# A grouped expert product with a seven-product output stage: the SyncE queue's loads are put in another order, and weight copies move to it from ScalarE

## The chip, the cores and the metric

The kernel runs on one core of a Trainium2 chip. The time is device microseconds of one execution; the kernel before takes 1514.25 us (median of 3 runs, 1511.62 to 1517.31). The engines are TensorE (PE), VectorE (DVE), ScalarE (ACT), GpSimd (POOL) and SyncE (SP); SP does nothing but wait, compute addresses and issue DMAs.

## The reference

128 samples of 64 tokens by 1024, each with an expert number 0 to 15. Each sample goes through its expert's 1024x1024 matrix, then through a feed-forward with eight low-rank parts, and is added to itself:

```python
def _L0_cond_ref(x, adapter_ids, weight):
    w = weight[adapter_ids]
    return jnp.einsum('bsi,boi->bso', x, w)

def _L0_ffn_ref(x, lora_A, lora_B, W, bias, lora_weights):
    h = jnp.einsum('bsd,nrd->nbsr', x, lora_A)
    coef = (SCALE * lora_weights)[:, None, None]
    lora_out = jnp.einsum('nbsr,nor->bso', h, lora_B * coef)
    base = jnp.einsum('bsd,od->bso', x, W) + bias
    return base + lora_out
x = x + _L0_ffn_ref(_L0_cond_ref(x, itok_B_0_15, L0_cond_weight), ...)
```

All in float32. The kernel splits each operand into a high part that TensorE takes as it is and a low rest, and adds three products (high by high, high by low, low by high).

## The kernel before

**First stage, the slots.** The samples are sorted by expert into 72 slots of two samples (128 tokens). For each slot the x rows are loaded into one of four buffers `x_raw` (POOL issues these DMAs), DVE transposes them (`x_turned`), ACT rounds them to the high part, DVE subtracts to get the low part (`x_ready`), PE multiplies with the expert's matrix (`tile_done`), ACT copies the result from PSUM to `stage` and issues its store to the DRAM scratch `y_scr` (`stored`). Expert matrices come in through `w_raw`, issued by SP whenever a slot opens a new expert (`load_next_expert`), and are turned, rounded and split by DVE and ACT. The last "expert" is `weff`, the low-rank parts folded into the base matrix; its transposed form is the right-hand side of the second stage.

**Combined weights.** The second stage computes a two-by-two block product with seven products instead of eight (`A11, A12, S2, S4, S1, S3, A22`). It needs four combined blocks of `weff` (T1 to T4). DVE makes them in 16 pieces during the first stage, and POOL stores them to the scratch tensors `comb_hi` and `comb_lo` (`piece_free` counts this). At the end of the first stage they are copied back: T2 by eight DMAs of 256 KB into the half of `w_hi`/`w_lo` of the last matrix that is no longer needed (`first_comb`, needed by product S2), and T1, T3, T4 by two DMAs of 3072 KB beside it (`other_combs`, into the place of the expert before the last, so only after the last slot is done; needed by S1, S3, A22). In the kernel before, ACT issues all ten and the load of the bias (`load_first_comb` and L702, L703).

**Second stage, 32 pairs.** A pair is two tiles, that is four samples. For pair p:

- SP loads the intermediate rows from `y_scr` into `y_raw`, which is two of the four `x_raw` buffers: two calls of `load_y`, each with eight DMAs of 64 KB (L330). Below this is Y(p). Its buffer is free when pair p-2 was turned (`y_turned`).
- SP loads the residual x rows of the four samples into `out_rows[q]`, q = p mod 2: `load_rest`, four DMAs of 256 KB (L340). This is R(p). Its buffer is free when the result of pair p-2 has been stored (`out_stored[q]`).
- DVE transposes Y(p) into four blocks (`turn_pair`, L971), adds them to the three sums (L977 to L982), ACT rounds the seven operands (L675), DVE subtracts for the low parts (`split_op`, L988).
- PE runs the seven products, twelve multiplies each (L1212, L1214, L1217).
- POOL adds the bias to R (`add_bias`, L495) and adds the common sums (`add_rows`, L499). DVE adds the other products from PSUM to the rows (`take`, L998; `take_common`, L1007).
- ACT issues the store of the result, four DMAs of 256 KB (`store_out`, L716). This is S(p).

DVE's `out_step(p)` begins with waiting for Y(p+1) and turning pair p+1, then takes the products of pair p, with the splits of pair p+1 between them. In PE's order for the first two pairs, pair 0 and then pair 1 run A11, A12, S2, S4, and after that pair 0 and pair 1 run S1, S3, A22. Each engine works through its own instructions strictly in written order; SP too, so a load behind a wait goes out after it.

**SP's order around the seam and in the loop.** After the last expert loads: `load_y` of the tiles 0 and 1 (Y(0)), R(0), the tiles 2 and 3 (Y(1)), R(1), Y(2), and then the loop with Y(3), R(2), Y(4), R(3), and so on. S(0) of the loop is the store that starts at 838.56, S(6) the one at 970.75.

Of the kernel before, what the change touches and what calls it, by code (L numbers as in the profile page):

```python
# [23 lines left out]
def grouped_adaln_ffn_kernel(nc, x, ids, w, lora_a, lora_b, base_w, bias, lora_weights, out):  # L24
# [36 lines left out]
    with ctx:  # L61
# [232 lines left out]
        def _(sp):  # L294
# [16 lines left out]
            def load_y(t, group, u):  # L311
# [7 lines left out]
                          for p in range(2)]  # L319
                if isinstance(group, int) and group == 0:  # L320
                    sp.wait_ge(x_turned, 2 * (t + SLOTS) - (2 * RING - 2))
                elif u % 2 == 0:
                    sp.wait_ge(y_turned, group * 8 + (4 * (u // 2) - 4))
                for p in range(2):
                    sp.wait_ge(stored[p], stores[p])

# [6 lines left out]
            def load_rest(p, q, free=None, count=0):  # L333

                samples = [entry(sp, order_sample, 4 * p + s, SAMPLES - 1) for s in range(4)]
                if free is not None:

                    sp.wait_ge(free, count)
# [40 lines left out]
            for u in range(AHEAD):  # L379
                if u < 2:  # L380
                    load_y(u, 0, u)
                load_next_expert(SLOTS - AHEAD + u)
            ranks = entry(sp, n_ranks, 0, EXPERTS)
            load_rest(0, 0, w_ready, sp.snap(ranks * CHUNKS + CHUNKS))
            for u in range(2, RING):
                load_y(u, 0, u)
# [4 lines left out]
            def load_pair(g, q):  # L391
                for h in range(2):
                    load_y(g * RING + (2 * q + h), g, 2 * q + h)

            load_pair(1, 0)
            with sp.Fori(0, PAIRS // 2 - 2) as g:
                load_pair(g + 1, 1)
                load_rest(g * 2 + 2, 0, out_stored[0], sp.snap(g * 64 + 64))
                load_pair(g + 2, 0)
                load_rest(g * 2 + 3, 1, out_stored[1], sp.snap(g * 64 + 64))  # L400
            load_pair(PAIRS // 2 - 1, 1)
            for q in range(2):
                load_rest(PAIRS - 2 + q, q, out_stored[q], 64 * PAIRS // 2 - 64)
# [123 lines left out]
        def _(act):  # L527
# [149 lines left out]
            ranks = entry(act, n_ranks, 0, EXPERTS)  # L677
            par = act.snap(ranks % 2)
            other = act.snap((ranks + 1) % 2)

            def load_first_comb():

                act.wait_ge(piece_free, PIECES + 1)
                act.wait_ge(w_ready, ranks * CHUNKS + CHUNKS)
                for comb, held in ((comb_hi, w_hi), (comb_lo, w_lo)):
# [565 lines left out]
```

## Time and profile before

| | |
|---|---|
| median of 3 runs | 1514.25 us |
| profiled execution | 1517.31 us |
| its span | 1515.5 us |
| PE busy | 1419.2 us, 94% of the span |
| DVE, ACT, POOL busy | 1023.2, 475.4, 676.5 us |
| DMA | 279.01 MB, 184 GB/s on average |
| first stage | to about 781 us |
| second stage | 789 us to the end |
| wait of POOL for R in the second stage | 75.9 us in 30 waits |
| wait of PE for ACT's rounding in the second stage | 50.5 us in 29 waits |

The span is the time between the first and the last instruction; the execution's own time is 1.8 us longer. A busy PE is not a PE at its peak: where other engines set the pace it waits 1.5 to 2 us in each step. The share of busy time is an average over two stages with different limits, so each part of the change is read in its own stretch.

### The profile page before, as it was taken

What the parts mean: (1) busy time and instruction counts of PE and PEld (TensorE: products, weight loads), DVE (VectorE), ACT (ScalarE), POOL (GpSimd) and SP (SyncE); (2) the same over time, 40 slices, a digit from 0 to 9 for tenths busy, and PEclk for the clock granted to TensorE, in tenths of its full rate; (3) what the DMA queues carried; (4) which work ended last, traced back from release to release, by engine and by line L of the source; (5) the groups of instructions that cost most, each with busy time, mean ns of one, the idle gap of its engine ahead of it and who ended that gap; (6) DMA issues with size and microseconds to landing.
All of it is one profiled execution on the core that took longest, in us unless ns stands there. A gap on an engine that the chain in (4) does not pass through costs nothing.

```text
span 1515.5 us, 33017 instructions
## 1 busy us (share of the span) xinstructions
PE 1419.2 (94%) x5882; PEld 1111.2 (73%) x5883; DVE 1023.2 (68%) x1580; ACT 475.4 (31%) x681; POOL 676.5 (45%) x875
## 2 busy tenths in 40 slices
PE   8999899999999999999986999999999999999996
PEld 4887678888887887877865767667667777777774
DVE  8866877687878686688824655765665576567554
ACT  5343444444444354344421211221221122122111
POOL 4365445555443654656002444345434534543453
PEclk9999999999999999999999999999999999999998
DMA  8967567677776676688588555655555565556544
GB/s 264 306 198 242 170 200 211 219 232 224 214 216 189 193 234 216 190 250 259 184 206 252 136 137 135 156 135 137 150 151 139 131 155 140 135 145 153 138 111 111
DMA packets 177327, 279.01 MB, mean 184 GB/s; under 512 B 33280, under 2 KB 145408, under 8 KB 169088
## 3 DMA queue, kind: packets, MB, share of 16 engines
q1 hardware_dynamic: 124576, 137.96, 34.9%
q10 hardware_dynamic: 27680, 82.33, 17.4%
q0 software_dynamic: 25024, 58.24, 12.5%
q14 instruction: 35, 0.29, 0.1%
q8 instruction: 12, 0.20, 0.1%
HBM read 194.51 MB, written 83.89 MB: 184 GB/s over the span
## 4 chain that ended last, share of the span: by engine, by line
issue 27%; DVE 19%; PE 19%; POOL 16%; ACTq 6%; ACT 5%; DVEq 2%; DMA 2%; SPq 2%; POOLq 2%
POOL rows_by L499 9%; PE ps L1099 6%; PE ps L1103 6%; PE ps L1106 6%; DVE op_lo L988 5%; POOL rows_by L495 5%; DVE w_lo L824 4%; ACTq L716 3%; DVE rows_by L759 2%; ACT op_hi L675 2%; DVE x_turn L855 2%; DVE block L971 2%; ACT w_hi L540 2%; DMA w_place<-in_L_cond_weight_dram 1%; ACTq L271 1%
## 5 line engine op out<-in xcount | busy, mean ns | idle before, releaser
L283 POOL DMA_DIRECT2D x_raws<-in_x_dram x560 | 299.7, 535 | 332.9 <-issue 163.4
L1212 PE MATMUL ps<-w_hi,op_hi 128*128 x896 | 256.3, 408 | 59.5 <-ACT op_hi L675 50.5
L499 POOL TENSOR_TENSOR rows_by<-rows_by,common 128x512 f32<-128x512 f32 x128 | 163.1, 1285 | 324.7 <-DVE op_lo L988 303.6
L998 DVE TENSOR_TENSOR rows_by<-ps,rows_by 128x512 f32<-128x512 f32 x160 | 107.0, 686 | 269.5 <-POOL rows_by L499 245.9
L1099 PE MATMUL ps<-w_hi,x_both 128*128 (+1 forms) x976 | 251.5, 399 | 12.4 <-issue 8.1
L1212 PEld LDWEIGHTS ps<-w_hi,op_hi 128*128 128x128 f32 x896 | 165.8, 190 | 123.0 <-issue 88.2
L1217 PE MATMUL ps<-w_hi,op_lo 128*128 x896 | 251.1, 403 | 2.7 <-DVE op_lo L988 2.7
L1214 PE MATMUL ps<-w_lo,op_hi 128*128 x896 | 251.4, 403 | 0.0
L1103 PE MATMUL ps<-w_hi,x_both 128*128 (+1 forms) x976 | 249.9, 397 | 0.0
L1106 PE MATMUL ps<-w_lo,x_both 128*128 (+1 forms) x976 | 247.4, 394 | 0.0
L1099 PEld LDWEIGHTS ps<-w_hi,x_both 128*128 128x128 f32 x976 | 184.1, 189 | 60.5 <-issue 15.2
L1103 PEld LDWEIGHTS ps<-w_hi,x_both 128*128 128x128 f32 x976 | 185.2, 190 | 45.8
L1106 PEld LDWEIGHTS ps<-w_lo,x_both 128*128 128x128 f32 x976 | 182.8, 187 | 44.9
L495 POOL TENSOR_TENSOR rows_by<-rows_by,bias_sb 128x1024 f32<-128x1024 f32 x64 | 152.8, 2388 | 137.2 <-DMA rows_by<-in_x_dram 75.9
L540 ACT ACTIVATE w_hi<-rows_by 128x1024 f32 (+1 forms) x136 | 144.3, 1062 | 196.7 <-DVE rows_by L759 195.9
L1217 PEld LDWEIGHTS ps<-w_hi,op_lo 128*128 128x128 f32 x896 | 172.0, 192 | 46.3 <-DVE op_lo L988 3.1
L1214 PEld LDWEIGHTS ps<-w_lo,op_hi 128*128 128x128 f32 x896 | 171.1, 191 | 42.5
L709 ACT ACTIVATE common<-ps 128x512 f32<-128x512 f32 x32 | 19.1, 597 | 565.7 <-PE ps L1217 427.3
L759 DVE STREAM_TRANSPOSE rows_by<-w_place 128x1024 f32<-128x1024 f32 x132 | 162.4, 1239 | 28.4 <-issue 14.9
L824 DVE TENSOR_TENSOR w_lo<-rows_by,w_hi 128x1024 f32 (+1 forms) x136 | 162.7, 1196 | 9.4 <-ACT w_hi L540 9.3
L988 DVE TENSOR_TENSOR op_lo<-block,op_hi 128x512 fp32r<-128x512 f32 x224 | 139.5, 693 | 22.1 <-ACT op_hi L675 22.1
L855 DVE STREAM_TRANSPOSE x_turn<-x_raws 128x256 f32<-128x256 f32 x288 | 102.4, 414 | 49.7 <-issue 32.2
(123 smaller groups left out, 897.2 us busy)
## 6 DMA issues: line engine op xcount, KB each, us to landing
w_place<-in_L_cond_weight_dram SPq DMA_DIRECT2D x480, 128.0 KB, 4.2
y_scr<-rows_by ACTq DMA_DIRECT2D x72, 512.0 KB, 4.9
x_raws<-in_x_dram POOLq DMA_DIRECT2D x560, 64.0 KB, 3.4
x_raws<-y_scr SPq DMA_DIRECT2D x512, 64.0 KB, 2.4
rows_by<-in_x_dram SPq DMA_DIRECT2D x128, 256.0 KB, 4.5
out_dram<-rows_by ACTq DMA_DIRECT2D x128, 256.0 KB, 4.1
weff<-fold_sb POOLq DMA_DIRECT2D x8, 512.0 KB, 10.9
piece_raw<-weff POOLq DMA_DIRECT2D x64, 64.0 KB, 4.1
```

The lines of the kernel that those rows point to most:

```text
L283: eng.dma_start(x_raw[b][BLK * q:BLK * (q + 1), 2 * h:2 * h + 2, :], rows[:, :, q * SEG:(q + 1) * SEG]).then_inc(loaded, 16)
L495: nc.gpsimd.tensor_tensor(out_rows[q][:, m, :], out_rows[q][:, m, :], bias_sb[:, :], ALU.add).then_inc(rest_biased, 1)
L499: nc.gpsimd.tensor_tensor(rows, rows, common[q][i][:, :], ALU.add).then_inc(common_added, 1)
L759: nc.vector.transpose(w_turn[c % TURN][:, :, :].rearrange("p t (m j) -> p m t j", j=BLK), raw.rearrange("p m (t i) -> p m t i", i=BLK)).th ...
L824: tt(lo, w_turn[c % TURN][:, :, :], hi, ALU.subtract).then_inc(w_ready, 1)
L988: tt(op_lo[q][i][:, :, :], block[q][i][:, :, :], op_hi[q][i][:, :, :], ALU.subtract).then_inc(op_ready, 1)
L1099: mm(ps[b][:, cols], x_hi[b][:, t, :], hi[t], start=t == 0, stop=False)
L1103: mm(ps[b][:, cols], x_lo[b][:, t, :], hi[t], start=False, stop=False)
L1106: last = mm(ps[b][:, cols], x_hi[b][:, t, :], lo[t], start=False, stop=t == KT - 1)
L1212: mm(bank[i], op_hi[q][i][:, t, :], hi[t], start=t == 0, stop=False)
L1214: mm(bank[i], op_hi[q][i][:, t, :], lo[t], start=False, stop=False)
L1217: last = mm(bank[i], op_lo[q][i][:, t, :], hi[t], start=False, stop=t == KH - 1)
```

## The change

Four things are changed, all in the order of SP's instructions and in what ACT issues at the seam.

1. SP's loop over pairs begins with Y(2) and not Y(3): the load of Y(2) ahead of the loop is gone, and in the loop Y(p), R(p) follow each other for the same p. The last R loads, which stood behind the loop, are now in it.
2. The load of tiles 2 and 3 (Y(1)) comes ahead of R(0).
3. The eight copies of T2 and the load of the bias are issued by SP instead of ACT: the copies after Y(1) and ahead of R(0), the bias after R(0). The 3072 KB copy into `w_hi` is issued by SP after a wait for the last slot, ahead of R(1); the one into `w_lo` stays with ACT, right behind the store of the last slot.
4. Inside `load_y` the wait for `stored` stands ahead of the wait for the buffer and not behind it.

```diff
+                for p in range(2):
+                    sp.wait_ge(stored[p], stores[p])
                 if isinstance(group, int) and group == 0:
                     sp.wait_ge(x_turned, 2 * (t + SLOTS) - (2 * RING - 2))
                 elif u % 2 == 0:
                     sp.wait_ge(y_turned, group * 8 + (4 * (u // 2) - 4))
-                for p in range(2):
-                    sp.wait_ge(stored[p], stores[p])
...
             for u in range(AHEAD):
-                if u < 2:
-                    load_y(u, 0, u)
+                load_y(u, 0, u)
                 load_next_expert(SLOTS - AHEAD + u)
+            load_y(AHEAD, 0, AHEAD)
+
             ranks = entry(sp, n_ranks, 0, EXPERTS)
-            load_rest(0, 0, w_ready, sp.snap(ranks * CHUNKS + CHUNKS))
-            for u in range(2, RING):
-                load_y(u, 0, u)
+            par = sp.snap(ranks % 2)
+            other = sp.snap((ranks + 1) % 2)
+
+            sp.wait_ge(w_ready, ranks * CHUNKS + CHUNKS)
+            sp.wait_ge(piece_free, PIECES + 1)
+            for comb, held in ((comb_hi, w_hi), (comb_lo, w_lo)):
+                for c in range(CHUNKS // 2):
+                    sp.dma_start(held[:, bass.ds(par, 1), CHUNKS // 2 + c, 0:KH, :].rearrange("p a t m -> p (a t) m").bitcast(f32),
+                                 comb[c * 4:(c + 1) * 4, :, T2 * P:(T2 + 1) * P].rearrange("g p f -> p g f")).then_inc(first_comb, 16)
+            load_rest(0, 0)
+
+            sp.wait_ge(x_ready, 2 * SLOTS)
+            sp.dma_start(bias_sb[:, :], bias.rearrange("(a n) -> a n", a=1).to_broadcast([P, D])).then_inc(bias_loaded, 16)
+
+            sp.wait_ge(tile_done, SLOTS)
+            sp.dma_start(beside(w_hi, other).bitcast(f32), comb_hi[:, :, P:HALF].rearrange("g p f -> p g f")).then_inc(other_combs, 16)
             for b in range(2):
                 sp.wait_ge(stored[b], 16 * (SLOTS // 2))
             load_rest(1, 1)
 
-            def load_pair(g, q):
-                for h in range(2):
-                    load_y(g * RING + (2 * q + h), g, 2 * q + h)
-
-            load_pair(1, 0)
-            with sp.Fori(0, PAIRS // 2 - 2) as g:
-                load_pair(g + 1, 1)
-                load_rest(g * 2 + 2, 0, out_stored[0], sp.snap(g * 64 + 64))
-                load_pair(g + 2, 0)
-                load_rest(g * 2 + 3, 1, out_stored[1], sp.snap(g * 64 + 64))
-            load_pair(PAIRS // 2 - 1, 1)
-            for q in range(2):
-                load_rest(PAIRS - 2 + q, q, out_stored[q], 64 * PAIRS // 2 - 64)
+            def out_step(g, q, last):
+                if not last:
+                    for h in range(2):
+                        load_y(g * RING + (RING + 2 * q + h), g + 1, 2 * q + h)
+                    load_rest(g * 2 + (q + 2), q, g * 64 + 64)
+
+            with sp.Fori(0, PAIRS // 2 - 1) as g:
+                for q in range(2):
+                    out_step(g, q, False)
...
             for u in range(RING):
                 slot = SLOTS - RING + u
...
                 if u == RING - 1:
-                    load_first_comb()
                     for i in (A11, A12, S2, S4, S1):
                         round_op(0, 0, i)
                 move_y(slot, u, slot // RING)
-            for comb, held in ((comb_hi, w_hi), (comb_lo, w_lo)):
-                act.dma_start(beside(held, other).bitcast(f32), comb[:, :, P:HALF].rearrange("g p f -> p g f")).then_inc(other_combs, 16)
+            other = act.snap((entry(act, n_ranks, 0, EXPERTS) + 1) % 2)
+            act.wait_ge(piece_free, PIECES + 1)
+            act.dma_start(beside(w_lo, other).bitcast(f32), comb_lo[:, :, P:HALF].rearrange("g p f -> p g f")).then_inc(other_combs, 16)
             for i in (S3, A22):
                 round_op(0, 0, i)
```

SP's queue of before, from the second half of Y(2) over the start of the loop (L396) to the load of R(2). `x_raws<-y_scr` is one DMA of a Y, `rows_by<-in_x_dram` one of an R, `order_tab` the table of positions:

```order
L330 ISA [waits stored1,stored0]
L330 DMA x_raws<-y_scr 32x2x256
...
L396 UNCONDITIONAL_BRANCH
...
L325 ISA [waits y_turned]
L330 ISA [waits stored1,stored0]
L330 DMA x_raws<-y_scr 32x2x256
...
L340 ISA [waits out_stored0]
L340 DMA rows_by<-in_x_dram 32x2048
```

The same place in the changed kernel, from the end of R(1) over the start of the loop (L411) to R(2):

```order
L340 DMA rows_by<-in_x_dram 32x2048
L411 UNCONDITIONAL_BRANCH
...
L326 ISA [waits stored1,stored0]
L330 ISA [waits y_turned]
L330 DMA x_raws<-y_scr 32x2x256
...
L340 ISA [waits out_stored0]
L340 DMA rows_by<-in_x_dram 32x2048
```

Before, one Y stands ahead of the loop and a second one in it ahead of R(2); after, only the one in the loop. Inside the loop the kinds of instructions alternate as before, but the Y behind each R is that of the next pair and no longer of the one after it.

ACT's queue of before at the seam, from the copies of T2 to the rounding of pair 0 and the copy from PSUM of the last slot (L574); `w_hi<-comb_hi 128x4x128` is one of the eight copies:

```order
L684 ISA [waits piece_free]
L687 ISA [waits w_ready]
L687 DMA w_hi<-comb_hi 128x4x128
...
L690 DMA bias_sb<-in_L_ffn_bias_dram 128x1024 [waits x_ready]
L675 ACTIVATE op_hi_0_96<-block_0_68 128x512 [waits y_turned]
...
L574 ACTIVATE rows_by<-ps 128x1024 [waits stored1,tile_done]
L569 DMA y_scr<-rows_by 128x1024 [waits moved]
L703 ISA
L703 DMA w_hi<-comb_hi 128x16x384
```

And SP's queue of the changed kernel there, where these copies now stand behind the last DMA of Y(1):

```order
L330 DMA x_raws<-y_scr 32x2x256
...
L392 ISA [waits piece_free,w_ready]
L392 DMA w_hi<-comb_hi 128x4x128
...
L340 DMA rows_by<-in_x_dram 32x2048
L397 DMA bias_sb<-in_L_ffn_bias_dram 128x1024 [waits x_ready]
L400 ISA [waits tile_done]
L400 DMA w_hi<-comb_hi 128x16x384
L271 TENSOR_LOAD order_tab [waits stored1,stored0]
```

ACT keeps the rounding of pair 0, the last slot's copy and store, and one copy of 3072 KB behind them; ten of its issues have gone to SP.

## Rows read from the trace of the kernel before

**Rows 1.** The page's busy line: busy us, share of the span, instructions.
```profile
PE 1419.2 (94%) x5882; PEld 1111.2 (73%) x5883; DVE 1023.2 (68%) x1580; ACT 475.4 (31%) x681; POOL 676.5 (45%) x875
```
**Rows 2.** Waits, 860 to 1478 us: who for whom, total us, times, longest.
```profile
DVE rows_by L998 <- POOL rows_by L499: 228.4, 28, 8.5
...
POOL rows_by L495 <- DMA rows_by<-in_x_dram: 71.1, 28, 2.9
```
**Rows 3.** Timeline of SP, 970 to 1016: start, length, instruction, idle before.
```profile
977.12 1.84 SPq L340 DMA_DIRECT2D rows_by<-in_x_dram  x4
980.77 13.47 SPq L330 DMA_DIRECT2D x_raws<-y_scr  x16
```
**Rows 4.** Timeline of ACT, 970 to 1016: the stores of pairs 6, 7, 8.
```profile
970.75 2.91 ACTq L716 DMA_DIRECT2D out_dram<-rows_by  x4
...
992.80 2.78 ACTq L716 DMA_DIRECT2D out_dram<-rows_by  x4
...
1014.74 1.57 ACTq L716 DMA_DIRECT2D out_dram<-rows_by  x3
```
**Rows 5.** Timeline of DVE, 970 to 1016: the turn of pair 9.
```profile
991.95 2.48 DVE L971 STREAM_TRANSPOSE block<-x_raws 128x512 f32<-128x512 f32 x4
```
**Rows 6.** Timeline of POOL, 970 to 1016.
```profile
1002.26 1.29 POOL L499 TENSOR_TENSOR rows_by<-rows_by,common 128x512 f32<-128x512 f32 x1 [9.70 <-DVE op_lo L988]
1006.08 2.38 POOL L495 TENSOR_TENSOR rows_by<-rows_by,bias_sb 128x1024 f32<-128x1024 f32 x1 [2.53 <-DMA rows_by<-in_x_dram]
```
**Rows 7.** Line L330, 993.5 to 994.2: last issue of Y(10), ns, landing.
```profile
L330 SPq DMA_DIRECT2D x_raws<-y_scr x1: 699/699/699, 993.5 to 993.5; - x1
...
DMA to landing us min/median/max: 4.5/4.5/4.5
```
**Rows 8.** Line L330, 988 to 1004: landing of ten issues.
```profile
DMA to landing us min/median/max: 2.3/2.4/4.5
```
**Rows 9.** Timeline of ACT, 700 to 900: the seam and S(0).
```profile
772.98 2.81 ACTq L687 DMA_DIRECT2D w_hi<-comb_hi  x4
...
786.15 1.83 ACTq L690 DMA_DIRECT2D bias_sb<-in_L_ffn_bias_dram  x1
788.03 2.71 ACT L675 ACTIVATE op_hi<-block 128x512 fp32r<-128x512 f32 x5 [16.68 <-issue]
...
792.22 0.39 ACTq L703 DMA_DIRECT2D w_hi<-comb_hi  x1
...
838.56 2.78 ACTq L716 DMA_DIRECT2D out_dram<-rows_by  x4
```
**Rows 10.** Timeline of ACT, 1455 to 1460: S(28).
```profile
1455.79 2.86 ACTq L716 DMA_DIRECT2D out_dram<-rows_by  x4
```
**Rows 11.** Timeline of DVE, 1470 to 1516: the last turn, turn(31).
```profile
1476.86 2.48 DVE L971 STREAM_TRANSPOSE block<-x_raws 128x512 f32<-128x512 f32 x4
```
**Rows 12.** Timeline of SP, 700 to 900: Y(0) and Y(1).
```profile
750.21 15.38 SPq L330 DMA_DIRECT2D x_raws<-y_scr  x16
...
775.76 13.07 SPq L330 DMA_DIRECT2D x_raws<-y_scr  x16
```
**Rows 13.** Timeline of PE, 700 to 900: pair 0's products one, two, three, five.
```profile
788.97 2.07 PE L1212 MATMUL ps<-w_hi,op_hi 128*128 x4 [7.48 <-ACT op_hi L675]
...
793.87 1.08 PE L1212 MATMUL ps<-w_hi,op_hi 128*128 x4
...
796.62 1.10 PE L1212 MATMUL ps<-w_hi,op_hi 128*128 x4
...
826.21 2.07 PE L1212 MATMUL ps<-w_hi,op_hi 128*128 x4 [7.34 <-issue]
```
**Rows 14.** Line L687, the eight copies of T2: issue to landing.
```profile
DMA to landing us min/median/max: 8.9/11.1/12.8
```
**Rows 15.** Timeline of POOL, 700 to 900: bias added to pair 0.
```profile
796.26 4.74 POOL L495 TENSOR_TENSOR rows_by<-rows_by,bias_sb 128x1024 f32<-128x1024 f32 x2 [61.34 <-DMA bias_sb<-in_L_ffn_bias_dram]
```
**Rows 16.** A stretch at the seam: us, busy by engine, clock, DMA share, GB/s.
```profile
796.00:800.00 4.00, 4.00 (x19) 3.21 (x18) 1.15 (x1) 1.64 (x3) 3.74 (x2) 1.00 1.05 385
```

More of the change, by code:

```diff
@@ L331, in load_y, with load_rest @@
                                      rows[:, :, q * SEG:(q + 1) * SEG]).then_inc(y_loaded[b], 16)
-            def load_rest(p, q, free=None, count=0):
+            def load_rest(p, q, stores=None):
                 samples = [entry(sp, order_sample, 4 * p + s, SAMPLES - 1) for s in range(4)]
-                if free is not None:
-                    sp.wait_ge(free, count)
+                if stores is not None:
+                    sp.wait_ge(out_stored[q], stores)
                 for s in range(4):
@@ L675, in round_op @@
                 nc.scalar.activation(op_hi[q][i][:, :, :], block[q][i][:, :, :], COPY).then_inc(op_rounded, 1)
[L677 to L684, printed above, removed]
-                for comb, held in ((comb_hi, w_hi), (comb_lo, w_lo)):
-                    for c in range(CHUNKS // 2):
-                        act.dma_start(held[:, bass.ds(par, 1), CHUNKS // 2 + c, 0:KH, :].rearrange("p a t m -> p (a t) m").bitcast(f32),
-                                      comb[c * 4:(c + 1) * 4, :, T2 * P:(T2 + 1) * P].rearrange("g p f -> p g f")).then_inc(first_comb, 16)
-                act.wait_ge(x_ready, 2 * SLOTS)
-                act.dma_start(bias_sb[:, :], bias.rearrange("(a n) -> a n", a=1).to_broadcast([P, D])).then_inc(bias_loaded, 16)
             for u in range(RING):
@@ L701, in _ @@
                 move_y(slot, u, slot // RING)
-            for comb, held in ((comb_hi, w_hi), (comb_lo, w_lo)):
-                act.dma_start(beside(held, other).bitcast(f32), comb[:, :, P:HALF].rearrange("g p f -> p g f")).then_inc(other_combs, 16)
+            other = act.snap((entry(act, n_ranks, 0, EXPERTS) + 1) % 2)
+            act.wait_ge(piece_free, PIECES + 1)
+            act.dma_start(beside(w_lo, other).bitcast(f32), comb_lo[:, :, P:HALF].rearrange("g p f -> p g f")).then_inc(other_combs, 16)
             for i in (S3, A22):
```

## The prediction

> Names: pair p (0 to 31) is one step of the output stage. Y(p) is the load of its intermediate rows (L330, 16 DMAs issued by SP), R(p) the load of its residual rows (L340, 4 DMAs by SP), turn(p) its four transposes on DVE (L971), S(p) the store of its result (L716, issued by ACT).
>
> **What bounds the kernel now.** I read the page first, then the waits by total, then the timeline of each engine in one step of the output stage and at the seam between the two stages. PE is busy 1419.2 of 1515.5 us [rows 1], so one is tempted to call the kernel PE-bound; the waits of the output stage say otherwise [rows 2]. From 860 to 1478 us, 28 times each, DVE waits for POOL's sums (228.4 us) and POOL for the R rows (71.1 us). That is a ring of engines closed by a DMA. In one step: S(6) starts at 970.75 and SP issues R(8) at 977.12, as soon as that store has landed; POOL gets such a load at 1006.08 after waiting 2.53 us for it, and S(8) starts at 1014.74 [rows 3, 4, 6]. Stores are 22.0 us apart, and the way round is store, landing, R, POOL's additions. Y is not on this ring: Y(10), issued from 980.77 and landed at 998.0, is first read one step after turn(9) at 991.95, so some 16 us later [rows 3, 5, 7].
>
> **The loop, part by part.** Before, SP issues Y(2) ahead of the loop and in it Y(3), R(2), Y(4), R(3): Y(p+1) goes out before R(p). After, Y(2) is the loop's first load, and the order is Y(2), R(2), Y(3), R(3): Y(p+1) stands behind R(p), and R(p) waits until S(p-2) has landed. No instruction is added; one pair of lookahead is gone. Behind SP's wait for the store now stand all 16 issues of Y(p+1), turn(p+1) waits for them, and behind turn(p+1) on DVE stand the takes and splits that POOL and the store of pair p need.
>
> The new ring, from S(p) to S(p+2), out of rows:
> - S(6) at 970.75 to R(8) at 977.12: 6.37 us [rows 3, 4].
> - R to the first issue of Y: 977.12 to 980.77, 3.65 us [rows 3].
> - The 16 issues take 13.47 us and the last of them 0.70, so it starts 12.77 us after the first [rows 3, 7]. This is SP's issue time; nothing waits in it.
> - The last issue lands 4.5 us after its start here, against a median of 2.4 and a least of 2.3 in its neighbourhood [rows 7, 8]. It is the one beside which a store begins: S(7) at 992.80, 0.7 us before this issue at 993.5 [rows 4, 7]. If the store between keeps its 22 us, the changed kernel has the same meeting, so I take 4.5.
> - turn(9) at 991.95 to S(8) at 1014.74 is 22.79 us, in which POOL waited 2.53 us for R [rows 4, 5, 6]. With the turn late R is there in time, and 20.26 us are left: DVE's work up to POOL's release at 1002.26, then POOL's additions.
>
> Sum: 6.37 + 3.65 + 12.77 + 4.5 + 20.26 = 47.55 us for two steps. Before, they take 1014.74 - 970.75 = 43.99 us here and (1455.79 - 838.56) / 14 = 44.09 on average between S(0) and S(28) [rows 9, 10]. The new ring is the longer one, so it sets the pace: one step of 22.0 us by the old ring, the next one 25.5.
>
> Over the stage: turn(31) was at 1476.86, 638.3 us after S(0) at 838.56 [rows 9, 11]. After: 14 x 47.55 + (6.37 + 3.65 + 12.77 + 4.5 = 27.29) = 693.0 us after S(0). The loss is 54.7 us. Bounds: with 2.3 us for the last landing it is 14 x 45.35 + 25.09 - 638.3 = 21.7 us. At the other end, 16 issues once took 15.38 us [rows 12]; 1.9 us more in each of the 15 rings would make it 83 us, but those had other control work among them. I take 54.7, since both 13.47 us and the meeting with the store recur with the loop.
>
> The Trainium skill ("DMA: Bandwidth & Descriptors", Issuing engines are not separate DMA queues) says that a sequencer's time to initiate a DMA is usually small relative to the DMA itself. By that rule Y would be in place soon after R and the loop would cost nothing, which leaves the seam's gain alone. The trace disagrees: 16 issues of 13.47 us in all, each landing 2.4 us after its start at the median [rows 3, 8].
>
> **The seam.** Before, ACT issues the eight 256 KB copies of the combined weights (L687) from 772.98 and the bias at 786.15, and only then rounds pair 0, at 788.03 [rows 9]. PE, whose slots end at 788.97 - 7.48 = 781.5, stands until 788.97, and its first product, at the half clock, takes 4.90 us against 2.75 of the next [rows 13]. Later PE stands 7.34 us until the two 3072 KB copies (L703, from 792.22) are in, and starts pair 0's fifth product at 826.21, at the half clock again (its first four multiplies take 2.07 us, as at 788.97) [rows 9, 13].
> After, ACT rounds pair 0 at about 773, and PE goes on at 781.5 for two products, to 787. The eight copies now stand behind Y(1) on SP. Y(0) is issued by 765.6; the 16 issues of Y(1), 13.07 us, and about 5 us of control work bring them to about 783.5, 10.5 us later than on ACT [rows 12]. The last of them landed at about 783 + 11 = 794 [rows 14]; shifted, with one 3072 KB copy beside them but no Y loads, I take 802 (between 798 and 808). So PE stands some 15 us at the third product instead of 7.48 at the first. R(0) and the bias, issued behind the copies, land near 807; POOL's two bias additions take 4.74 us [rows 15], DVE's first take is released at about 812, and pair 1's splits stand behind it. Four products of pair 1 (11 us) bring PE to 822 to 824. The high 3072 KB copy is issued by SP at about 800 and at the 385 GB/s of this seam [rows 16] needs 8.2 us: it is in by 816, so PE does not wait for it and has no half-clock product there. Against 826.21 and the 2.2 us of half clock that is a gain of 4.4 to 6.4; I take 5. Bounds: a gain of 12 if the copies land at 798 and the bias is not late, a loss of 8 if SP's chain of copies, R(0), bias and big copy runs 13 us later than I think.
> The two waits that change places inside the Y load cost and give nothing, since both must hold before the same DMA. Y(1) loaded earlier can help only turn(1), which no longer waits for ACT's rounding of pair 0 either; that is within the bounds.
>
> **The end.** turn(31) comes after a longer idle stretch of PE, so the last products may start at the half clock; the row at 788.97 shows 4.90 - 2.75 = 2.15 us for that. I take 1.
>
> **Sum.** -5 + 54.7 + 1 = +50.7. The profiled execution took 1517.31 us (span 1515.5), 3.1 above the median of 1514.25. So it would become 1568, and the median 1565.
>
> **Rivals.**
> - *The meeting with the store dissolves.* If the stores spread evenly, 23 us apart, Y's last issue at S + 22.8 comes just before the next store and lands in 2.3 to 3 us. Then the loop loses 22 to 31 us, and the median is 1532 to 1541. For it: most issues of Y land in 2.4 us [rows 8]. Against it: the store between is released by the old ring at 22.0 us, before that last issue, and nothing holds it back.
> - *The late turn is absorbed, and the kernel is faster.* DVE idles 228.4 / 28 = 8.2 us in each step and POOL 9.70 [rows 2, 6], and a turn up to 2.5 us late costs nothing, since POOL waits for R that long. Now the turn starts 991.95 - 970.75 = 21.2 us after the store; this rival holds if Y lands within 23.7 us of it instead of 27.3. Then only the seam is left, -5 to -12, a median of 1502 to 1509. Against it: the last issue alone is 22.8 us behind the store.
> - *The seam loses.* The eight copies land at 808 or later and pair 1 waits for the bias: +8 at the seam, the loop as forecast, 1578.
> - *Nothing changes.* The loop is as long as before because Y(p+1) is not where I read it, and the seam gives under 5: 1510 to 1517.
>
> **Chances.** Forecast 0.62, dissolved meeting 0.17, seam loses 0.10, absorbed 0.08, nothing 0.03. About 0.5% is what a measurement of this kernel can tell from no change. Faster 0.08, same 0.03, slower 0.89. The range for 8 in 10 goes from 1534, inside the dissolved meeting, to 1577, just short of the losing seam; the forecast's own is 1555 to 1573.
>
> **What would show it.** In the profile after: stores alternately about 22 and 25.5 us apart; in every second step DVE's first transpose released by the DMA of x_raws after 5 to 6 us of idle time, and no wait of POOL for R; each Y issued directly behind the R before it. At the seam: no wait of PE at 781.5, a long one at its third product for the copies, and none for the big copies. The prediction is wrong if the steps stay at 22 us or DVE's waits for Y are short, and its seam is wrong if S(0) comes after 838.6.

## The result and the profile after

The changed kernel takes 1563.31 us, median of 4 runs (1562.09 to 1564.9), against 1514.53 us (1511.62 to 1517.31) for the kernel before on the same chip: a ratio of 1.0323, with a 95% interval from 1.0301 to 1.0344. The profiled execution took 1566.14 us with a span of 1564.3, so 48.8 us more than that of before (1517.31). All line numbers from here on are those of the kernel whose rows are shown.

The waits by total of the changed kernel, from 860 to 1520 us of its output stage (waiting engine, tile and line, who ended the wait; us in total, times, longest):

```profile
POOL rows_by L509 <- DVE op_lo L983: 369.6, 28, 16.1
...
DVE rows_by L993 <- POOL rows_by L509: 166.1, 26, 7.4
DVE block L966 <- DMA x_raws<-y_scr: 94.3, 28, 6.3
```

The third line is new: DVE's first transposes now wait for the load of the intermediate rows, Y, 94.3 us in all. DVE's wait for POOL's sums fell from 228.4 to 166.1 us, and POOL's wait for the residual rows, 71.1 us in 28 waits before [rows 2], is 21.7 us in 14: one wait in every second step.

The timeline of SP in the changed kernel, two steps (start, duration, line, operation, count):

```profile
959.55 1.82 SPq L340 DMA_DIRECT2D rows_by<-in_x_dram  x4
963.60 13.41 SPq L330 DMA_DIRECT2D x_raws<-y_scr  x16
985.14 1.84 SPq L340 DMA_DIRECT2D rows_by<-in_x_dram  x4
988.64 13.38 SPq L330 DMA_DIRECT2D x_raws<-y_scr  x16
1007.30 1.83 SPq L340 DMA_DIRECT2D rows_by<-in_x_dram  x4
```

The timeline of DVE there, its four transposes of each pair, with the idle time before them:

```profile
958.78 2.49 DVE L966 STREAM_TRANSPOSE block<-x_raws 128x512 f32<-128x512 f32 x4 [6.15 <-DMA x_raws<-y_scr]
...
979.02 2.49 DVE L966 STREAM_TRANSPOSE block<-x_raws 128x512 f32<-128x512 f32 x4 [0.65 <-DMA x_raws<-y_scr]
...
1006.50 2.49 DVE L966 STREAM_TRANSPOSE block<-x_raws 128x512 f32<-128x512 f32 x4 [6.26 <-DMA x_raws<-y_scr]
```

The timeline of ACT there, the stores:

```profile
979.03 2.73 ACTq L711 DMA_DIRECT2D out_dram<-rows_by  x4
...
1000.93 2.83 ACTq L711 DMA_DIRECT2D out_dram<-rows_by  x4
```

Read one ring in these: S(6) at 979.03, R(8) at 985.14, Y(9) from 988.64 with its last issue some 13 us later, turn(9) at 1006.50 after 6.26 us of idle time, and S(8) at 1026.75. In the step before, R(7) at 959.55 and Y(8) from 963.60 lead to turn(8) at 979.02, which waited only 0.65 us. So every second turn waits some 6.2 us for its load, and the ones between hardly at all. Stores are alternately 21.9 and 25.8 us apart (979.03, 1000.93, 1026.75), where before they were an even 22.0 [rows 4].

POOL in the changed kernel, in the same two steps:

```profile
969.10 1.29 POOL L509 TENSOR_TENSOR rows_by<-rows_by,common 128x512 f32<-128x512 f32 x1 [15.95 <-DVE op_lo L983]
970.36 2.38 POOL L505 TENSOR_TENSOR rows_by<-rows_by,bias_sb 128x1024 f32<-128x1024 f32 x1
...
992.29 2.40 POOL L505 TENSOR_TENSOR rows_by<-rows_by,bias_sb 128x1024 f32<-128x1024 f32 x1 [1.67 <-DMA rows_by<-in_x_dram]
```

Behind a late turn POOL finds its residual rows in place (970.36, no wait; 2.53 us before [rows 6]); in the step between it still waits for them, 1.67 us. So the two rings alternate, the old one in one step and the new one in the next, which was the forecast.

The seam in the changed kernel, SP (Y(0) and Y(1), the eight 256 KB copies, then R(0), the bias and the high 3072 KB copy):

```profile
750.99 35.45 SPq L330 DMA_DIRECT2D x_raws<-y_scr  x32
787.38 4.86 SPq L392 DMA_DIRECT2D w_hi<-comb_hi  x4
792.36 7.24 SPq L392 DMA_DIRECT2D w_lo<-comb_lo  x4
802.06 1.92 SPq L340 DMA_DIRECT2D rows_by<-in_x_dram  x4
804.02 0.42 SPq L397 DMA_DIRECT2D bias_sb<-in_L_ffn_bias_dram  x1
804.65 0.41 SPq L400 DMA_DIRECT2D w_hi<-comb_hi  x1
```

and PE in it (groups of four multiplies; pair 0's third product, the last third of pair 1's first, pair 0's fifth):

```profile
804.02 2.07 PE L1207 MATMUL ps<-w_hi,op_hi 128*128 x4 [18.63 <-issue]
...
816.39 1.20 PE L1212 MATMUL ps<-w_hi,op_lo 128*128 x4 [2.87 <-DVE op_lo L983]
...
826.48 1.11 PE L1207 MATMUL ps<-w_hi,op_hi 128*128 x4
```

PE stands 18.63 us at its third product instead of 7.48 at its first [rows 13]. The 7.34 us wait for the big copies is gone, and so is the half clock behind it: the group at 826.48 takes 1.11 us at a granted clock of 1.00 (2.4 GHz), the one at 826.21 before took 2.07 at 0.50 (1.2 GHz). But its start is the same, to 0.3 us, although PE's last slot had ended 1.7 us earlier than before.

### The profile page after: what moved, and what is told of

The parts are those of the page before. It is cut to its first block, busy times and chain, and to the rows that moved or that the text cites. A ratio compares the mean times of both kernels' runs of the same rounds, so it can differ in the third digit from the quotient of the medians.

```text
span 1564.3 us, 33026 instructions
## 1 busy us (share of the span) xinstructions
PE 1433.8 (92%) x5882; PEld 1126.0 (72%) x5883; DVE 1023.6 (65%) x1580; ACT 482.7 (31%) x681; POOL 676.2 (43%) x875
## 4 chain that ended last, share of the span: by engine, by line
issue 21%; DVE 17%; SPq 17%; PE 14%; DMA 11%; POOL 9%; ACT 4%; ACTq 3%; DVEq 2%; POOLq 2%
SPq L330 11%; DVE w_lo L819 4%; DMA x_raws<-y_scr 4%; PE ps L1094 4%; DMA out_dram<-rows_by 4%; PE ps L1098 4%; POOL rows_by L509 4%; PE ps L1101 4%; POOL rows_by L505 3%; DVE op_lo L983 3%; DVE rows_by L754 3%; SPq L271 3%; DVE x_turn L850 2%; DVE block L966 2%; ACT w_hi L550 2%
## 5 line engine op out<-in xcount | busy, mean ns | idle before, releaser
L1207 PE MATMUL ps<-w_hi,op_hi 128*128 x896 | 263.9, 419 | 64.6 <-ACT op_hi L685 43.6
L1212 PE MATMUL ps<-w_hi,op_lo 128*128 x896 | 258.6, 412 | 32.2 <-DVE op_lo L983 32.2
L1094 PE MATMUL ps<-w_hi,x_both 128*128 (+1 forms) x976 | 249.7, 397 | 13.9 <-ACT x_both L558 6.7
L1207 PEld LDWEIGHTS ps<-w_hi,op_hi 128*128 128x128 f32 x896 | 176.3, 199 | 117.5 <-issue 76.0
L1209 PE MATMUL ps<-w_lo,op_hi 128*128 x896 | 258.9, 412 | 0.0
L1209 PEld LDWEIGHTS ps<-w_lo,op_hi 128*128 128x128 f32 x896 | 177.7, 198 | 45.3
L685 ACT ACTIVATE op_hi<-block 128x512 fp32r<-128x512 f32 x224 | 126.4, 622 | 96.6 <-DVE block L966 68.9
L966 DVE STREAM_TRANSPOSE block<-x_raws 128x512 f32<-128x512 f32 x128 | 79.7, 680 | 116.4 <-DMA x_raws<-y_scr 107.9
```

Source lines behind the costliest of these rows:

```text
L1094: mm(ps[b][:, cols], x_hi[b][:, t, :], hi[t], start=t == 0, stop=False)
L1207: mm(bank[i], op_hi[q][i][:, t, :], hi[t], start=t == 0, stop=False)
L1209: mm(bank[i], op_hi[q][i][:, t, :], lo[t], start=False, stop=False)
L1212: last = mm(bank[i], op_lo[q][i][:, t, :], hi[t], start=False, stop=t == KH - 1)
```

## The experiments

The first stage has the same code in every kernel here and still ends anywhere between 775.5 and 780.1 us (the start of its last group of products), so a seam is measured from its own last slot, in one of two ways: from the start of that last group, or from ACT's copy of that slot's result, which comes 2.1 us later when ACT is free. The two are never mixed in one comparison. In the kernel before and in experiment 1 ACT is still issuing the weight copies then (its copy waits until 790.65 and 785.35), so for them only the first measure holds.

By that measure S(0) comes 59.1 us behind the last group in the kernel before and 55.2 in experiment 1, which has the same seam (in its profile ACT's four `w_lo` copies took 6.57 us to issue, in before's 10.22). With the changed kernel's seam it comes 58.8 us behind it in the changed kernel itself, and 57.1 to 59.8 in the profiles of experiments 2 to 6. So one profile fixes the length of a seam only to some 3 us.

**1 and 2. The parts apart.** Two kernels share out the change. One has before's seam with the loop and the order of waits of after:

```diff
-            load_pair(1, 0)
-            with sp.Fori(0, PAIRS // 2 - 2) as g:
-                load_pair(g + 1, 1)
-                load_rest(g * 2 + 2, 0, ...)
-                load_pair(g + 2, 0)
-                load_rest(g * 2 + 3, 1, ...)
+            with sp.Fori(0, PAIRS // 2 - 1) as g:
+                for q in range(2):
+                    out_step(g, q, False)      # Y(2g+2+q), then R(2g+2+q)
```

> The kernel before with the changed kernel's loop over pairs (Y(2) inside the loop, Y(p+1) behind R(p)) and the changed order of the two waits in the Y load, and with the seam of before. Theory (the lost lookahead is the whole loss, out of a ring store, R, Y, turn, store of 47.4 us for two steps as the changed kernel's trace shows): 53 us of loop less 2.3 us in the last step, 1565 us, two-step distance of the stores 47.4. Rival (the loss comes in part from what the seam leaves behind, since SP carries the weight copies and R(1) lands at 824 instead of 810): clearly under 1555, and a two-step distance that starts near 44 and grows.

Measured: 1555.9 us (4 runs, 1555.53 to 1569.2), ratio 1.0297 [1.0258, 1.0336]. S(0) at 833.10 and S(28) at 1491.29 make 47.01 us for two steps. So the loop alone gives most of the loss. The expected 1565 us was missed by 9, and the result lies between theory and rival (under 1555). In its profile, 38.6 us longer than that of before, turn(31) fell 46.3 us further behind S(0), where the changed kernel's fell 53.0; S(0) came 5.5 us earlier; and the end took 2.3 us less. The distance of two steps does not start near 44 and grow, as the rival has it: S(2) is already 47.3 us behind S(0). Three of the four runs took 1555.5 to 1555.9 us and one 1569.2; no run shows why.

The other has after's seam and before's loop and waits (in after, `for g` and `out_step` replaced by before's `load_pair` loop):

> The changed kernel's seam (weight copies, bias and the high big copy issued by SP) with the loop and the Y load's waits of before. Theory (the seam gives back nothing: S(0) is 56.9 us after the last slot's product in the changed kernel and 57.1 before): 1514 us, within 0.2% of before, and S(0) 57 us after PE's last slot product. Rival (the forecast's term of 5 us, hidden in the changed kernel's trace by its own loop): 1509 us, S(0) 52 us after it.

Measured: 1518.41 us, ratio 1.0021 [1.0011, 1.003]. The seam gives nothing: S(0) comes 58.8 us behind the start of the last group (779.74 to 838.53) against 59.1 before (779.46 to 838.56), and 56.7 us behind ACT's copy of the last slot (781.80). The kernel even takes 3 us more than before, which SP's timeline of it explains:

```profile
804.89 0.41 SPq L400 DMA_DIRECT2D w_hi<-comb_hi  x1
807.85 5.30 SPq L340 DMA_DIRECT2D rows_by<-in_x_dram  x4
814.53 31.96 SPq L330 DMA_DIRECT2D x_raws<-y_scr  x32
849.37 2.23 SPq L340 DMA_DIRECT2D rows_by<-in_x_dram  x4
```

R(2) stands behind 32 issues, Y(2) and Y(3), and goes out at 849.37, 4.7 us later than before (844.72), with S(0) at the same time. S(1) then comes 26.5 us behind S(0), against 22.3 before. In the changed kernel itself Y(3) stands behind R(2), so this cost is not in it.

**3 and 4. How much of Y may stand behind R.** After's seam, with 8 of the 16 issues of Y(p+1) behind R(p) and 8 ahead:

```diff
+            with sp.Fori(0, PAIRS // 2 - 2) as g:
+                load_rest(g * 2 + 2, 0, ...)
+                load_half(g + 1, 1, 1)      # second tile of Y(2g+3)
+                load_half(g + 2, 0, 0)      # first tile of Y(2g+4)
+                load_rest(g * 2 + 3, 1, ...)
+                load_half(g + 2, 0, 1)
+                load_half(g + 2, 1, 0)
```

> The changed kernel, but only the second tile of Y(p+1), 8 of its 16 issues, stands behind R(p); the first tile is issued one place earlier, ahead of R(p). Same DMAs, same bytes, same waits. Theory (what counts is when Y's last issue starts after the store, 22.8 us; with 8 issues less it is 15.6, Y is in place before the turn): no loss from the loop, stores 22.0 us apart, 1513 us. Rival (the loss is traffic: Y's packets right behind R's slow R or the store): most of the loss stays, above 1540.

Measured: 1514.74 us, ratio 1.0000 [0.999, 1.0009]; two steps take 44.1 us. Then 12 behind and 4 ahead (of the first tile, only the first sample's four issues stay ahead):

> The changed kernel, but 4 of the 16 issues of Y(p+1) (the first sample of its first tile) stand ahead of R(p) and 12 behind it. Theory (a threshold: the loop loses only what Y lands later than some 23.7 us after the store; with 12 behind, the last issue starts near 19.8, before the next store, and lands 2.4 us later at 22.2): no loss from the loop, 1512 to 1520 us. Rival (the loss goes with the number of issues behind R in proportion, 0 at 8 and 49 at 16): 24 us of loss, 1538 us.

Measured: 1513.44 us, ratio 0.9999 [0.9988, 1.0011]. A cost in proportion to the issues behind R is out. Two rows of its waits, 860 to 1470 us:

```profile
POOL rows_by L517 <- DMA rows_by<-in_x_dram: 63.2, 28, 2.9
...
DVE block L978 <- DMA x_raws<-y_scr: 4.3, 11, 0.6
```

With 12 issues the turn already waits for Y at times, but by 0.6 us at most, and POOL still waits for R in every step. Lateness is free until it has used up POOL's wait for R; with 12 issues it has not, with 16 it has, and the last four are worth the whole loss. They make Y later in two ways: four more issues, and a last issue that meets the next store. With 12 the last issue starts 2.9 us ahead of that store and lands in 2.3 us; experiment 6 takes the two ways apart.

**5. More lateness.** The changed kernel with four more reads of SP's tables between R(p) and Y(p+1):

```diff
                 if not last:
+                    for s in range(4):
+                        entry(sp, order_sample, g * 8 + (4 * q + s), SAMPLES - 1)
                     for h in range(2):
```

> The changed kernel with four more table reads on SP between each R and the Y behind it, whose values nobody uses; a read with its address work took 0.55 us, so 2.2 us in all, no DMA added. Theory (SP's time between the store and Y's last issue is on the critical ring one for one): two-step distance 47.4 + 2.2 = 49.6 less at most 2.1 where the last issue no longer meets the store, 1578 to 1594 us. Rival (Y's landing is bound by the DMA engines or by something else in the step): under 1568.

Measured: 1600.91 us (2 runs), ratio 1.0565 [1.0546, 1.0585]; 7 us above the range I had given. SP, with R(20), Y(21), R(21), Y(22), R(22):

```profile
1292.81 1.84 SPq L340 DMA_DIRECT2D rows_by<-in_x_dram  x4
1298.88 13.41 SPq L330 DMA_DIRECT2D x_raws<-y_scr  x16
1318.34 1.83 SPq L340 DMA_DIRECT2D rows_by<-in_x_dram  x4
1325.00 14.59 SPq L330 DMA_DIRECT2D x_raws<-y_scr  x16
1342.47 1.84 SPq L340 DMA_DIRECT2D rows_by<-in_x_dram  x4
```

and DVE, turn(21) and turn(22):

```profile
1314.27 2.49 DVE L968 STREAM_TRANSPOSE block<-x_raws 128x512 f32<-128x512 f32 x4 [2.86 <-DMA x_raws<-y_scr]
1341.62 2.49 DVE L968 STREAM_TRANSPOSE block<-x_raws 128x512 f32<-128x512 f32 x4 [7.80 <-DMA x_raws<-y_scr]
```

Here the turns of both parities wait for Y. In the even rings (from S(6) to S(28) on), R goes out 7.95 us behind its store on average instead of 6.10, since SP is still issuing Y when the store has landed. From Y(9) on the last issue of these rings no longer meets a store (the store starts 0.2 to 1.0 us behind it), and it lands in 2.5 us on average against 4.55 in the changed kernel. The two steps still take 49.8 us, 2.4 more: R to Y grew by 2.54 (6.06 against 3.52), store to R by 1.85, and the landing gave 2.05 back. So the meeting did dissolve, and it gained nothing, because SP's own queue, and in the odd rings the same path with 13.9 us of issue, took the time up. Over 15 turns of the ring, 2.4 us each, that is the 36.0 us by which turn(31) fell further behind S(0) (727.3 against 691.3). What I had not seen is that a later Y can make SP itself late for the next R.

**6. The meeting with the store.** The changed kernel, where the odd pairs store one of their four samples; three quarters of the odd pairs' output are left out, so this is no usable kernel:

```diff
             # SP, the wait for the store ahead of R
-                    load_rest(g * 2 + (q + 2), q, g * 64 + 64)
+                    load_rest(g * 2 + (q + 2), q, (g * 16 + 16) if q else (g * 64 + 64))
...
             # ACT, the store
-                for s in range(4):
+                for s in range(1 if q else 4):
                     act.dma_start(out[...], ...)
```

> The changed kernel, but the result of every odd pair is stored only for its first sample: one DMA of 256 KB instead of four, so three quarters of the odd pairs' output is left out. The even pairs, whose stores release the late Y loads, are whole. Theory (the last issue of Y lands in 4.6 us instead of 2.3 because the store of the odd pair starts beside it): the landing falls to 2.3 to 3, two-step distance 47.4 - 2 = 45.4 or a little over, 1563 - 28 = 1535 us (1533 to 1545). Rival (the long landing belongs to the last issue of a row of 16, whatever the store does): 1560 to 1565 us.

Measured: 1531.59 us (2 runs), ratio 1.0124 [1.0106, 1.0143]. The DMA rows for the last issue of Y beside the store between, first in the changed kernel (issue at 954.0, S(5) at 953.31):

```profile
DMA to landing us min/median/max: 4.6/4.6/4.6
```

then with the thin store (issue at 903.0, store at 902.36):

```profile
L330 SPq DMA_DIRECT2D x_raws<-y_scr x1: 808/808/808, 903.0 to 903.0; - x1
DMA to landing us min/median/max: 2.6/2.6/2.6
```

DVE in this kernel:

```profile
880.79 2.49 DVE L966 STREAM_TRANSPOSE block<-x_raws 128x512 f32<-128x512 f32 x4 [0.90 <-DMA x_raws<-y_scr]
905.84 2.49 DVE L966 STREAM_TRANSPOSE block<-x_raws 128x512 f32<-128x512 f32 x4 [4.17 <-DMA x_raws<-y_scr]
```

The late turn waits 4.17 us, 2.0 less, and two steps take 45.43 us, also 2.0 less, as expected; the time is 1.4 us below the range given. The edit also lets the odd pairs' R go out sooner (4.5 us behind its store on average instead of 6.25), but of the even ring only the last landing changed, from 4.55 to 2.52 us on average; each other part is the same to 0.02 us. Of the 48.8 us lost, 30 hang on one 64 KB load of each ring that starts 0.7 us behind a 1 MB store (1.0323 - 1.0124 of the time before; 15 rings of 2.0 us give the same).

**7 and 8. A seam that gains.** The eight copies stand between Y(0) and Y(1) on SP; ACT rounds pair 0, then issues the bias and R(0); the loop is that of before:

```diff
             # SP, after Y(0): the eight copies (L392), then
             for u in range(2, RING):
                 load_y(u, 0, u)
...
             # ACT, after rounding pair 0
+            act.dma_start(bias_sb[:, :], ...)
+            act.dma_start(out_rows[0][...], x[...])     # R(0), four times
```

> A new seam with the loop of before: SP issues the eight weight copies right behind Y(0) and ahead of Y(1), and ACT issues the bias and R(0) behind the rounding of pair 0, ahead of the last slot's copy; the big copies stay as in the changed kernel. Theory (in the changed kernel PE stood 18.6 us at its third product because Y(1)'s 16 issues stood ahead of the copies on SP, and pair 1 then waited for the bias behind them): copies land near 780 to 788, S(0) comes some 40 to 45 us after the last slot's product instead of 57, 1500 us (1497 to 1506). Rival (the DMA engines, not the order of the queue, set the seam; the same bytes must pass): S(0) above 53 us, 1511 us or more.

Measured: 1509.37 us, ratio 0.9977 [0.9967, 0.9986]. That is 3 us above the range expected. S(0) came just outside the 40 to 45 us expected, 45.9 us behind the last slot's copy (781.67 to 827.55), 11 us sooner than in experiment 2. But R(2) went out at 841.03 behind the 32 issues of Y(2) and Y(3), and S(1) came 29.1 us behind S(0), 7 us of the gain given back. That lateness of R(2) had been left out of the expectation. The same seam with the loop of experiment 3:

> The seam of copies_first with the loop in which 8 of Y's 16 issues stand behind R. Theory (with the half order R(2) goes out behind one tile of Y(3) less than with the loop of before, so it doesn't stand behind a queue of Y loads at the seam; otherwise the loops are equal): the same as copies_first or up to 4 us faster, 1497 to 1504. Rival (the half order has a cost of its own): slower than copies_first by over 3 us.

Measured: 1500.65 us, ratio 0.9916 [0.9903, 0.993]. SP in it, R(1), then Y(2) with the first tile of Y(3), then R(2):

```profile
793.92 8.77 SPq L340 DMA_DIRECT2D rows_by<-in_x_dram  x4
804.07 20.88 SPq L330 DMA_DIRECT2D x_raws<-y_scr  x24
831.00 2.10 SPq L340 DMA_DIRECT2D rows_by<-in_x_dram  x4
```

With 24 issues ahead of it instead of 32, R(2) is out at 831.0, and S(0) at 824.71 and S(1) at 846.68 are 22.0 us apart: nothing is given back. I had expected at most 4 us from this and it was 9. It beats both kernels, the one before by 0.8%.

**9 and 10. What the seam of the changed kernel lacks.** Once with the bias and R(0) issued by ACT as above, once with the copies moved ahead of Y(1) and the rest left as it is:

> The changed kernel, but ACT issues the bias and R(0) behind the rounding of pair 0; the eight weight copies stay on SP behind Y(1). Read from its trace: the time from the last slot's product to S(0), 56.9 us in the changed kernel. Theory (two late things stand in a row at the seam: PE's third product waits for the copies, and pair 1's splits for the bias addition; only the second, 2.9 us of PE's waiting, goes): 54 us. Rival (the copies land earlier too, since R(0) and the bias no longer follow them): under 50 us.

> The changed kernel, but SP issues the eight weight copies between Y(0) and Y(1); R(0) and the bias stay on SP behind Y(1). Read from its trace: the time from the last slot's product to S(0). Theory: PE's 18.6 us wait at its third product goes almost wholly, but the bias still comes behind Y(1), near 795 to 800, and then POOL's 4.7 us hold pair 1: 50 to 53 us. Rival (the order of the copies alone is the seam): 46 us as with both moved.

One run of each, 1560.49 and 1557.79 us. From the last slot's copy to S(0) the first takes 53.0 us (779.08 to 832.04) and the second 51.7 (777.59 to 829.26), against 56.7 in experiment 2 and 45.9 with both. From the start of the last group it is 55.0 and 53.7 us, both below the 57.1 to 59.8 of the six profiles with the changed kernel's seam. PE, first with the early rows:

```profile
802.83 2.07 PE L1209 MATMUL ps<-w_hi,op_hi 128*128 x4 [18.22 <-issue]
```

then with the early copies:

```profile
797.18 2.07 PE L1210 MATMUL ps<-w_hi,op_hi 128*128 x4 [8.43 <-ACT op_hi L688]
...
807.84 2.08 PE L1215 MATMUL ps<-w_hi,op_lo 128*128 x4 [6.89 <-DVE op_lo L986]
```

The early rows leave the wait for the copies and take that for pair 1's splits away. The early copies take the wait for the copies away altogether (the last of the eight has landed at 778.6), but a wait that had been hidden behind it appears: Y(1), now issued behind the copies from 775.3, lands at 795.4, and PE stands 8.43 us until pair 1 is rounded. The wait for pair 1's splits, which stand behind the bias (landed at 801.8), grows from 2.87 to 6.89 us. Alone the two moves are worth 3.7 and 5.0 us in these single profiles, together 10.8.

**11 and 12. One more step.** Experiment 8 with the second tile of Y(1) issued by ACT and R(0) by SP, beside experiment 8 once more:

> copies_first_half, but ACT issues the second tile of Y(1) behind the bias, ahead of the last slot's copy, and SP issues R(0) ahead of the first tile. Theory (in copies_first_half PE waits 8.5 us for pair 1's operands because Y(1), issued by SP alone from 776.4 for 14.2 us, lands only at 796; two queues issue at the same time): Y(1) lands near 789, S(0) 4 to 6 us earlier, 1495 us, 0.988 of before. Rival (the transfers share the DMA engines, and the copy of the last slot by ACT comes later, which delays the big copies): no gain against copies_first_half, 1500 or more.

> The same kernel as copies_first_half, timed beside two_issuers on the same chip so that the two can be compared: 0.992 of before.

Measured: 1501.2 us, ratio 0.9923 [0.991, 0.9937], and 1501.02 us, 0.9924 [0.9911, 0.9938]. The repeat holds the gain of experiment 8. The second issuer brings no time, though in its trace S(0) comes 43.0 us behind the last slot's copy (782.71 to 825.71) against 45.7 in the repeat (779.79 to 825.51). That copy itself comes 2.9 us later there. Most of this is the scatter of the first stage: PE's last group starts at 780.13 there and at 777.73 in the repeat, 2.4 us later, and ACT's copy of the slot before, ahead of all the new issues, is 2.4 us later too (770.99 against 768.59). At most 0.5 us is left for ACT's issues. Why the medians of five runs show no gain, though S(0) comes sooner behind the last group (45.6 us against 47.8, and 48.9 in experiment 8), stays open; the intervals would hide some 2 us.

## Why the prediction held where it did, and where it did not

**The loop: right, 54.7 forecast and 53.0 measured.** turn(31) comes at 1527.97, 691.3 us behind S(0) at 836.64; before it was 638.3 [rows 9, 11]. From S(0) to S(28), at 1500.70, two steps take 47.43 us, where 47.55 were forecast. Its terms, as averages over the twelve rings of the even pairs 6 to 28:

| ring from S(p) to S(p+2) | forecast us | measured us |
|---|---|---|
| store to R | 6.37 | 6.10 |
| R to first issue of Y | 3.65 | 3.52 |
| first to last issue | 12.77 | 12.82 |
| last issue to landing | 4.5 | 4.55 |
| landing to turn | 0 | 0.20 |
| turn to next store | 20.26 | 20.25 |

The term on which most hung was the landing of 4.5 us. The rival of the dissolved meeting stood on it, and experiment 6 shows its price: 30 us. That the steps would alternate, one at 22 by the old ring and one at 25.5, came out as 21.8 and 25.6. Experiments 3 and 4 show that the ring closes only with the last four issues, as its sum requires.

A rival that the prediction did not list is PE's clock. The late turn makes PE wait in each ring, and behind that the granted clock is lower for a while: from 860 us to the end of the loop it is 0.93 on average, against 0.99 before (860 to 1520 and 860 to 1478 us). Two stretches, 10.00 and 3.20 us long; behind the times of the five engines stand the granted clock, DMA's share and GB/s:

```profile
914.00:924.00 10.00, 8.12 (x20) 5.79 (x19) 9.83 (x17) 3.31 (x6) 2.35 (x2) 0.50 0.54 132
...
1108.40:1111.60 3.20, 3.20 (x9) 2.53 (x8) 3.20 (x7) 0.55 (x2) 0.00 (x0) 0.50 0.30 85
```

The first ring has 10 us at half the clock (1.2 GHz), the second about 3. Yet from turn(5) at 911.33 to S(4) at 931.55 it takes 20.22 us, and from turn(13) at 1101.45 to S(12) at 1121.70 20.25: the same, and the same as the 20.26 forecast from a step of before at the full clock (1.00 from 975 to 1015). So the lower clock is a consequence of the late turn and costs nothing in this loop; the path from turn to store runs through DVE and POOL, not through PE.

**The seam: forecast -5, nothing measured; this term was mis-sized.** S(0) came 1.9 us earlier than before, but the first stage had ended 1.7 us earlier too (its last group of products starts at 777.80, before at 779.46). So the seam itself gained about 0.2 us in these two profiles, which is less than a seam scatters; that it is worth nothing is held up by experiments 3 and 4, where it stands with loops that cost nothing and the ratio is 1.0000 and 0.9999. The prediction's own sign for a wrong seam, S(0) after 838.6, did not show, but only by the luck of the earlier first stage. What the prediction said of PE's waits was of the right kind: none at 781.5, a long one at the third product, none for the big copies. The two sizes under it were wrong. First, the copies were to start at about 783.5, and they started at 787.38. I took 13.07 us for Y(1)'s issues from a row of before, and here they took 17.4 (from 769.1 to 786.4): its two tiles are 3.6 us apart, and the last seven issues take up to 1.35 us each where 0.56 is the least. The last copy landed at 803.8 where 802 was taken, and PE was ready for it at 785.4 and not at 787, so its wait was 18.63 and not 15. Second, R(0) and the bias were to land near 807: the bias landed at 810.2, being issued behind R(0) at 804.02, and POOL's and DVE's work came behind it:

```profile
810.31 4.70 POOL L505 TENSOR_TENSOR rows_by<-rows_by,bias_sb 128x1024 f32<-128x1024 f32 x2 [74.61 <-DMA bias_sb<-in_L_ffn_bias_dram]
...
815.05 0.69 DVE L993 TENSOR_TENSOR rows_by<-ps,rows_by 128x512 f32<-128x512 f32 x1 [16.74 <-POOL rows_by L505]
```

(POOL's and DVE's rows of the changed kernel.) DVE's first take was 3 us later than forecast, so pair 1's splits made PE wait 2.87 us at 816.39. Experiments 9 and 10 bear both halves out: each move alone buys some 4 to 5 us, in one profile each.

**The end: forecast +1, measured -2.3; here the step that failed is a term left out.** From turn(31) to the last store before took 1509.10 - 1476.86 = 32.24 us. ACT's last stores after:

```profile
1548.23 2.73 ACTq L711 DMA_DIRECT2D out_dram<-rows_by  x4
...
1557.93 2.73 ACTq L711 DMA_DIRECT2D out_dram<-rows_by  x4
```

1557.93 - 1527.97 is 29.96 us. The forecast's 1 us was for products at the half clock. They came (the granted clock was 0.57 from 1535 to 1539) and cost nothing, as in the loop: S(31) follows S(30) by 9.70 us in both kernels, and S(30) stands 20.26 us behind turn(31), as in every late step. Before it was 22.5, and POOL waited 2.28 us for R in that step (at 1490.73); now it doesn't. That was in the prediction's own sum for each ring, and it was left out of the last one.

**The sum.** 53.0 for the loop, -1.9 for S(0) and -2.3 for the end make 48.8, the difference of the two profiled executions. The forecast's 50.7 missed by 1.9: the loop's term was 1.7 too long, the end's 3.3, and the seam's, with the first stage's scatter in it, 3.1 too favourable. So the total is closer than the terms deserve.

**Where the loss of experiment 1 differs.** With before's seam the same loop costs 47.01 us for two steps, 0.42 less than in the changed kernel. Over the rings of pairs 6 to 28 the last landing averages 4.2 us there against 4.55, and the issues 12.66 against 12.82. Its late steps are of two kinds, 24.7 to 25.0 us and 25.4 to 25.8, where all of the changed kernel's are 25.3 to 25.8. That is how, not why; the intervals of the two ratios overlap, and the cause stays open.

Of the rule that a sequencer's time to start a DMA is usually small beside the DMA (the Trainium skill, "DMA: Bandwidth & Descriptors", Issuing engines are not separate DMA queues) the runs say that it does not hold for this load: each of the 16 issues takes 0.84 us of SP's time (13.4 us in all) where its DMA lands 2.3 us after it starts, and experiments 3 and 4 show that it is the number of issues behind the wait that decides.

## What to carry to other kernels

Before a load is moved behind a wait, walk the ring that it closes: the wait, every issue between, the last landing (in the traffic it will meet, not at its median), and the work behind it; below the length of the old ring the move is free, above it every microsecond counts in each turn. A ring of this kind may be entered with part of the load: here 12 of 16 issues behind the wait cost nothing, and the last 4 cost 49 us. At a seam, look at what each queue issues in a row: the copies on which the next stage waits belong ahead of loads that are wanted later, and those 11 us are kept only if the first wait of the loop is not queued behind a lookahead too long.

## What the runs showed of the hardware that I had not expected

- A 64 KB load that starts 0.7 us behind a 1 MB store lands after 4.6 us instead of 2.3. I had taken that from the trace, but not that it is worth 30 us of the whole.
- In the odd rings of experiment 5 the store started amid the issues, 4.3 us ahead of the last one, and first to last issue took 13.9 us on average instead of 12.85: a store beside them makes issues slower, not only landings.
- The granted clock was 0.50 for 92 us of the changed kernel's loop and for 17 us of that of before, and this cost no time: the rings with 10 us of it are as long as those with 3.
- The first stage, with the same code in every kernel, ended between 775.5 and 780.1 us. A gain of 2 us at the seam can't be read from one profile without taking it relative to that end.
